# Turning the adjacency in 32x32 blocks on VectorE with strip moves by DMA, in a four-layer graph network

## The diff under test

VectorE now does all turning of the adjacency and of the probabilities, in blocks of 32x32, from `arow` into `blocks`. Within a 128x128 tile each block is then on the wrong partitions, so sixteen DMAs per row tile, all issued by SyncE, move strips of 32 partitions from `blocks` to `columns`. There is one buffer of each. ScalarE and VectorE split `columns` into the two float16 parts in `pT`, which now holds a whole row tile twice over. Layer 3 turns its tiles again instead of reading them from DRAM. The rows of x are no longer resident: each finished row goes to DRAM as it is and turned (by VectorE, with the strips put right by four DMAs), and comes back. In the prologue x is turned on TensorE as before, with a scale for each row, and six buffers instead of two take the adjacency for the row sums. The scores have four banks instead of three.

```diff
-        xrow = sb("xrow", [P, TILES, D])
-        arow = sb("arow", [P, 2, NP])
-        pT = sb("pT", [P, RING, 2, 512], F16)
+        arow = sb("arow", [P, 2, MAIN + SQ])
+        blocks = sb("blocks", [P, GROUPS, TILES, SQ])
+        columns = sb("columns", [P, GROUPS, TILES, SQ])
+        pT = sb("pT", [P, 2, BLOCKS, P], F16)
...
-        score_bank, turn_bank, out_bank, q_bank = bank[0:3], bank[3:5], bank[5:7], bank[7]
+        score_bank, q_bank, out_bank = bank[0:SCORE_BANKS], bank[5], bank[6:8]
...
# SyncE
-                def keep_turned(t, s):
-                def load_turned(t, s):
+            for t in range(TILES):
+                first_pass(t)
+            def move(l, t, s):
+                sp.wait_ge(flipped, l * TILES + t + 1)
+                if not isinstance(t, int):
+                    sp.sem_inc(flip_due, 1)
+                for h in range(2):
+                    at_least(sp, half_lo[h], l * TILES + t)
+                    if not isinstance(t, int):
+                        sp.sem_inc(flip_due, 1)
+                    for i in (2 * h, 2 * h + 1):
+                        for g in range(GROUPS):
+                            sp.dma_start(columns[g * SQ:(g + 1) * SQ, i, :, :],
+                                         blocks[i * SQ:(i + 1) * SQ, g, :, :]).then_inc(moved[h], 16)
+            def store_turned(l, t, s):
+                sp.wait_ge(x_flipped, l * TILES + t + 1)
...
+                for i in range(GROUPS):
+                    whole_tile = xt_dram[l, bass.ds(t, 1), :, i * P:(i + 1) * P].rearrange("a (g q) n -> (a q) g n", g=GROUPS)
+                    sp.dma_start(whole_tile, xt[i * SQ:(i + 1) * SQ, s, :].rearrange("p (g n) -> p g n", g=GROUPS))\
+                        .then_inc(xt_out[s], 16)
+            def fetch_turned(l, t):
...
+                sp.dma_start(blocks_flat[:, at:at + D], xt_dram[l - 1, t]).then_inc(x_back[t % X_RING], 16)
+                def body(t, s, l=l):
+                    move(l, t, s)
+                    if not (isinstance(t, int) and t >= LAST):
+                        load(l, t + 2, s)
+                    elif l < 3:
+                        load(l + 1, t - LAST, s)
+                    if l < 3 and not (isinstance(t, int) and t < BEHIND):
+                        store_turned(l, t - BEHIND, (s - BEHIND) % 2)
...
# TensorE
-                def turn_group(t, s, g):
-                        last = nc.tensor.transpose(b[:, n * P:(n + 1) * P], arow[:, s, k * P:(k + 1) * P], ident[:, :])
+                def aggregate(t, s, l=l):
+                    first = isinstance(t, int) and t == 0
+                    at_least(pe, out_taken, l * TILES + t - 1)
+                    if first and l:
+                        pe.wait_ge(v_lo, (l + 1) * TILES)
+                    for h in range(2):
+                        pe.wait_ge(half_lo[h], l * TILES + t + 1)
+                    for k in range(TILES):
...
+                            last = nc.tensor.matmul(out_bank[s][:, :], pT[:, s, ph * TILES + k, :], v16[:, k, vh, :],
+                                                    start=(k == 0 and ph + vh == 0), stop=(k == TILES - 1))
+                    last.then_inc(used, 1)
...
# ScalarE
+                def split_hi_of(t, s, l=l):
+                    factor = 2.0 ** P_BITS if is_attention[l] else ascale[:, 0:1]
+                    at_least(act, used, l * TILES + t - 1)
+                    for h in range(2):
+                        act.wait_ge(moved[h], (l * TILES + t + 1) * MOVED)
+                        nc.scalar.activation(half_of_pT(s, h), columns[:, 2 * h:2 * h + 2, :, :], ACT.Copy, scale=factor)\
+                            .then_inc(half_hi[h], 1)
...
# VectorE
+            def flip(l, t, s):
+                if is_attention[l]:
+                    dve.wait_ge(exps_done, (l - 1) * TILES + t + 1)
+                else:
+                    dve.wait_ge(a_in[s], a_loaded(l, t, s))
+                for h in range(2):
+                    at_least(dve, moved[h], (l * TILES + t) * MOVED)
+                dve.sem_inc(flip_taken, 1)
+                nc.vector.transpose(blocks[:, :, 0:TILES - 1, :].rearrange("p g k n -> p k g n"),
+                                    arow[:, s, 0:MAIN].rearrange("p (k g n) -> p k g n", g=GROUPS, n=SQ))
+                for c in range(len(TAIL_COPIES)):
+                    last = nc.vector.transpose(blocks[:, c, TILES - 1, :], arow[:, s, MAIN:MAIN + SQ])
+                last.then_inc(flipped, 1)
+                def split_lo_of(t, s, halves_=(0, 1), l=l):
...
+                    for h in halves_:
+                        dve.wait_ge(half_hi[h], l * TILES + t + 1)
+                        for i in (2 * h, 2 * h + 1):
+                            rows_i = slice(i * SQ, (i + 1) * SQ)
+                            nc.vector.scalar_tensor_tensor(pT[:, s, TILES:BLOCKS, rows_i], columns[:, i, 0:TILES - 1, :], factor,
+                                                           pT[:, s, 0:TILES - 1, rows_i], ALU.mult, ALU.subtract)
...
+                        nc.vector.scalar_tensor_tensor(third, columns[64:96, 2 * h:2 * h + 2, TILES - 1, :],
+                                                       factor if is_attention[l] else factor[64:96], third,
+                                                       ALU.mult, ALU.subtract).then_inc(half_lo[h], 1)
+                def rows(t, s, l=l):
+                    first, last = isinstance(t, int) and t == 0, isinstance(t, int) and t >= LAST
+                    if is_attention[l] and not is_tail(t):
+                        for c in range(CHUNKS):
+                            if c == 0 and not first:
+                                update(t - 1, 1 - s)
+                            take_scores(t + 1, 1 - s, c)
+                            if c == 2 and not last:
+                                query_low(t + 2, s)
+                            if c in (1, 2):
+                                split_lo_of(t, s, (c - 1,))
...
+                        row_max(t + 1, 1 - s)
+                        flip(l, t + 1, 1 - s)
+                        if l == 1 and not last:
+                            nonzero(t + 2, s)
+                        return
...
+                    if not last:
+                        flip(l, t + 2, s)
+                    if not is_tail(t):
+                        split_lo_of(t + 1, 1 - s)
+                    if not first:
+                        update(t - 1, 1 - s)
+                        normalise(t - 1, 1 - s)
+                        if l == 0:
+                            flip_x(t - 1, 1 - s)
```

More of the change, by code:

```diff
@@ L53, with is_tail @@
 RSQRT_D = float(D) ** -0.5
-FIRST, LAST = 2, TILES - 2
-PRESTAGED = 4
+FIRST, LOOP_END, LAST = 4, TILES - 4, TILES - 2
 TAIL_COPIES = (0, 32, 64)
-X_LOADS = 1 + len(TAIL_COPIES)
-def loaded(t, s):
-    return (t - s) * 8 + 16 * (len(TAIL_COPIES) if isinstance(t, int) and t == TILES - 1 else 1)
+SUM_SLOTS = 6
+SQ = 32
+PROJECTED = TILES // 3
+SUMMED_AT = (7, 14)
+GROUPS = P // SQ
+X_RING = 5
+X_EARLY = 13
+MOVES = 8
+def is_tail(t):
+    return isinstance(t, int) and t == TILES - 1
 def width(c):
     return min(512, N - 512 * c)
-def blocks(g):
-    return range(4 * g, min(4 * g + 4, TILES))
 def at_least(engine, semaphore, value):
@@ L85, in over_tiles, with per_slot @@
         body(t, t % 2)
-    with engine.Fori(FIRST, LAST - 1, 2) as t:
+    with engine.Fori(FIRST, LOOP_END - 1, 2) as t:
         body(t, 0)
         body(t + 1, 1)
-    for t in range(LAST, end):
+    for t in range(LOOP_END, end):
         body(t, t % 2)
+def per_slot(l, t, s, one=16, tail=None):
+    tail = one if tail is None else tail
+    layer = TILES // 2 * one + (tail - one if s == (TILES - 1) % 2 else 0)
+    return l * layer + (t - s) * (one // 2) + (tail if is_tail(t) else one)
 def graph_layers(nc, x, adj, w0, b0, wq1, wk1, wv1, wq2, bq2, wk2, bk2, wv2, bv2, w3, b3, out):
-    split_dram = nc.dram_tensor("split_weights", [6, P, 2 * KD * D], F16, kind="Internal").ap()
-    turned_dram = nc.dram_tensor("turned_adjacency", [TILES, P, 2, NP], F16, kind="Internal").ap()
+    split_dram = nc.dram_tensor("split_weights", [5, P, 2 * KD * D], F16, kind="Internal").ap()
+    x32_dram = nc.dram_tensor("x_rows", [3, TILES, P, D], F32, kind="Internal").ap()
+    xt_dram = nc.dram_tensor("x_turned", [3, TILES, P, D], F32, kind="Internal").ap()
     V0, V1, V2, V3, M1, M2 = range(6)
+    STORED = {V1: 0, V2: 1, V3: 2, M1: 3, M2: 4}
     LAYERS = range(4)
@@ L174, in graph_layers @@
[L174 to L181, removed]
+                 m16[:, :, :, :].rearrange("p h k n -> p (h k n)").bitcast(F32)]
+        blocks_flat = blocks[:, :, :, :].rearrange("p g k n -> p (g k n)")
+        columns_flat = columns[:, :, :, :].rearrange("p g k n -> p (g k n)")
@@ new lines, in graph_layers, with x_group, x_first @@
+        pT_whole = pT[:, :, :, :].rearrange("p s b n -> p (s b n)").bitcast(F32)
+        X_FIRST = (5, 5, 10)
+        def x_group(g):
```

(224 more changed lines are left out.)

975 lines of the change are left out of this document (374 added, 601 removed).

## What the kernel has to compute

```python
# x: [2708, 512]; adj: [2708, 2708], sparse and weighted; all float32
deg = max(count of adj != 0 in each row, 1)
# layer 0:  dis = (adj.sum(1) + 1e-8) ** -0.5
x = layernorm(x + ((dis[:, None] * adj * dis) @ x) @ W0.T + b0)
# layer 1:  attention, the logits multiplied by adj
x = layernorm(x + softmax((x @ WQ1) @ (x @ WK1).T * adj / sqrt(512)) @ (x @ WV1))
# layer 2:  attention, adj added twice to the logits (q, k, v have biases)
x = layernorm(x + softmax(q @ k.T / sqrt(512) + adj + adj) @ v)
# layer 3:  a = (adj + I) / deg
x = layernorm(x + relu((a @ x + x) @ W3 + b3))
```

## Baseline

| | us |
|---|---|
| median of 3 runs | 2519.12 (2515.39 to 2520.12) |
| profiled execution: its own time | 2522.46 |
| profiled execution: span | 2520.3 |
| TensorE busy (matmul) | 2423.3 (96%) |
| VectorE busy | 1247.0 (49%) |
| ScalarE busy | 594.2 (24%) |
| GpSimd busy | 111.1 (4%) |
| chain of waits: product with v, L592 | 36% |
| chain of waits: turning by TensorE, L571 | 6% |

### One profiled run, no edit

One profiled execution on the slowest core, in us unless ns is written; L12 is line 12 of the kernel. 1 busy time (PEld: TensorE's weight loads), 2 busy tenths in 40 slices (PEclk: granted clock), 3 DMA queues, 4 the chain that ended last, 5 costly groups with the idle time before them and its releaser, 6 DMA issues.

```text
span 2520.3 us, 37993 instructions
## 1 busy us (share of the span) xinstructions
PE 2423.3 (96%) x13948; PEld 1308.2 (52%) x13948; DVE 1247.0 (49%) x2254; ACT 594.2 (24%) x943; POOL 111.1 (4%) x193
## 2 busy tenths in 40 slices
PE   7197999999999999999999999999999999999998
PEld 4043555555555555555555555555555555544443
DVE  3886666664444444444444445555555554433323
ACT  2584222223222212222223222222222222300000
POOL 0110000002000000000001000000000000100000
PEclk9598999999999999999999999999999999999999
DMA  8674555541111111111111011111111111023332
GB/s 301 251 262 136 177 168 170 173 145 63 40 45 44 42 37 44 44 38 38 44 49 45 17 45 45 44 44 37 42 44 44 33 42 57 0 87 121 132 111 95
DMA packets 73917, 214.01 MB, mean 85 GB/s; under 512 B 6810, under 2 KB 40602, under 8 KB 67026
## 3 DMA queue, kind: packets, MB, share of 16 engines
q1 hardware_dynamic: 73150, 208.12, 24.8%
q0 software_dynamic: 720, 5.24, 0.5%
HBM read 170.83 MB, written 42.51 MB: 85 GB/s over the span
## 4 chain that ended last, share of the span: by engine, by line
PE 79%; issue 13%; DVE 4%; DMA 2%; ACT 0%; POOL 0%; SPq 0%; POOLq 0%; DVEq 0%
PE bank L592 36%; PE bank L619 24%; PE bank L571 6%; PE bank L553 6%; PE bank L602 5%; DMA arow<-in_adj 2%; DVE deg L856 2%; PE bank L501 1%; PE bank L539 1%; DMA v<-in_L_gnn_Wk 1%; DVE v L967 0%; DVE xmax L905 0%; PE bank L494 0%; DVE w L896 0%; DVE pT L896 0%
## 5 line engine op out<-in xcount | busy, mean ns | idle before, releaser
L592 PE MATMUL bank<-v,pT 128*128 128x512 f16 x4224 | 966.3, 380 | 3.6 <-DVE v L967 2.1
L592 PEld LDWEIGHTS bank<-v,pT 128*128 128x128 f16 x4224 | 413.7, 98 | 434.0 <-issue 3.3
L619 PE MATMUL bank<-xT,qT 128*128 128x512 f16 (+1 forms) x3168 | 631.1, 354 | 0.5 <-DVE qT L1005 0.5
L619 PEld LDWEIGHTS bank<-xT,qT 128*128 128x128 f16 x3168 | 293.2, 98 | 293.4 <-DVE qT L1005 1.0
L592 PE MATMUL bank<-v,arow 128*128 128x512 f16 x1408 | 304.1, 379 | 0.0
L984 DVE SCALAR_TENSOR_TENSOR pT<-bank,pT 128x512 f16<-128x512 f32 (+1 forms) x264 | 169.5, 642 | 223.8 <-ACT pT L751 223.8
L751 ACT ACTIVATE pT<-bank 128x512 f16<-128x512 f32 (+1 forms) x264 | 148.2, 561 | 555.2 <-PE bank L571 555.2
L553 PE MATMUL bank<-w,xT 128*128 128x512 f16 x1056 | 244.4, 382 | 9.5 <-DVE xT L955 9.0
L571 PE MATMUL bank<-ident,arow 128*128 128x128 f32 x1452 | 224.1, 273 | 11.7 <-DVE pT L984 10.8
L592 PEld LDWEIGHTS bank<-v,arow 128*128 128x128 f16 x1408 | 137.8, 98 | 166.1
L571 PEld LDWEIGHTS bank<-ident,arow 128*128 128x128 f32 x1452 | 180.8, 141 | 80.5 <-DVE pT L984 11.3
(11 more groups left out here) (129 smaller groups left out, 1224.3 us busy)
## 6 DMA issues: line engine op xcount, KB each, us to landing
arow<-in_adj SPq DMA_DIRECT2D x63, 768.0 KB, 4.2
arow<-in_adj SPq DMA_DIRECT2D x63, 586.0 KB, 3.8
arow<-turned_adjacency SPq DMA_DIRECT2D x22, 1408.0 KB, 6.2
arow<-in_adj SPq DMA_DIRECT2D x21, 1354.0 KB, 6.5
turned_adjacency<-pT SPq DMA_DIRECT2D x110, 256.0 KB, 2.5
xrow<-in_x SPq DMA_DIRECT2D x1, 5376.0 KB
out_x<-xrow SPq DMA_DIRECT2D x21, 256.0 KB
split_weights<-pT POOLq DMA_DIRECT2D x3, 1024.0 KB, 4.1
```

What stands on the lines that cost most here:

```text
L592: last = nc.tensor.matmul(out_bank[s][:, :], left, v16[:, k, vh, :], start=(k == 0 and ph + vh == 0), stop=(k == TILES - 1))
L619: last = nc.tensor.matmul(score_bank[c % 3][:, 0:w], qT[:, s, qh, k, :], xT[:, xh, k, 512 * c:512 * c + w], start=(n == 0), stop=(n == 3 * ...
```

## Expected

The prediction took TensorE to bound the kernel before nearly everywhere after the prologue. Attention layers -121, projections -20, layer 0 -37 and layer 3 +14 summed to -164 us, so 2355 us, between 2295 and 2455.

## Measured

The kernel now needs 5.0% more time.

The kernel after takes 2642.5 us, median of 4 runs (2639.65 to 2646.48), against 2518.24 us before: 4.96% slower (ratio 1.0496, 95% interval 1.0477 to 1.0514). The forecast was 2355 us, faster. The profiled execution of after has a span of 2641.9 us; TensorE is busy for 2307.6 us (87%, from 96%), VectorE for 1657.8 us (63%, from 49%).

A forecast was written before the change was run, and what follows sets the result against it.

The forecast's parts named there:

- The loop of layers 0 and 3: One-buffer loop of turning, half split, sixteen issues and landing: 14.8 us a tile; layer 0 -37 us, layer 3 +14.
- The way to be slower: If each small move costs 1 us of the queue: loop 23.5 us, time about 2740 us; chance of slower 0.14.
- Attention layers: Layers 1 and 2: transposes leave TensorE, scores and query hide turning and moves; 2.75 us a tile, 121 us saved.
- the lower figure that the prediction had from the chain of waits: Transposes' 6% of the chain of waits over 66 tiles: 2.3 us per row tile; 2.75 was taken.
- Projections: Layers 1 to 3: x turnings leave TensorE, 35 us, of which 20 counted as rows return through DRAM.
- The prologue: Before layer 0's product: stays bound by reading the adjacency; six buffers change little.

## Review

### Why the prediction was wrong

The main cause of the measured 2642.5 us: layers 0 and 3 became bound by a closed loop around one buffer, and sixteen small transfers issued one behind the other on SyncE's queue are its largest term. Turning a tile (3.2 us) waits until the strips of the tile before have landed; the moves wait for turning and for the first half of the low split (2.0); then come sixteen issues of 0.63 us (10.0) and a tail of 3.5 until the last strip has landed. That makes 18.8 us in the tile shown (median of the tiles 18.5 in layer 0 and 19.0 in layer 3) where TensorE's product needs 13.9. Layer 0 grew from 362.5 to 413.2 us and layer 3 from 311.4 to 432.5. With the same bytes moved in eight transfers instead of sixteen (strips misplaced) the kernel took 2420.6 us and a tile of layer 3 13.76 us. With the strips shared between two queues, and the adjacency load held until they had landed, it took 2480.55 us. With half the bytes in sixteen transfers (half of each strip left out) it still took 2590.53 us.

Point by point:

- **The loop of layers 0 and 3: right in form, wrong in size.** The prediction named this loop and made it 14.4 us, 14.8 with waits: turning 3.3, half split 1.7, sixteen issues at 0.43 us 6.9, landing 2.5. Measured in one tile: 3.2, 2.0, 10.0 and 3.5 (from the end of the last issue). The issue is the step that failed: it was priced at 6.9 us a tile and took 10.0, 3.1 us more, where the whole loop came out 4.0 us above 14.8. Its price was read from a 128-partition load from DRAM early in the trace of before (0.43 us); after, the adjacency load in the same loop still takes 0.42, but strips of 32 partitions from SBUF to SBUF follow one another at 0.63. Most of the rest is the tail, which coincides with GpSimd's transfers of x. Error on 44 tiles, by stages: layer 0 at +51 us instead of -37, layer 3 at +121 instead of +14, 195 us of the 287 by which the sum was off.
- **The way to be slower was the true one.** The prediction gave 1 us a move and 2740 us as the strongest way to be slower, at a chance of 0.14. At 0.63 us it came true in part. The margin was thin: before, layer 3 had no turning at all and took 14.2 us a tile, so a loop forecast at 14.8 was already above it, and whatever the loop took beyond 14.8 was added to the time in full.
- **Attention layers: the mechanism held, half of the gain did not arrive.** Without the transposes a tile takes 30.21 us instead of 32.61: 2.40 saved, where 2.75 was taken; the lower figure that the prediction had from the chain of waits, 2.3, was the better one. Of 44 x 2.40 = 106 us only 52 arrived. In the middle tiles scores and query hide the loop. At the first and the last tile of a layer little or nothing does: TensorE waits 9.03 and 11.25 us in layer 1 for the low split, which is 20.3 of the 24.1 us that layer 1 fell short of 22 x 2.40, and the product after the longer wait takes 15.78 us instead of 13.97.
- **Projections: nothing of 20 us arrived.** The transposes of x left TensorE, but rows now come back through DRAM: before the second projection of layer 1 TensorE stands still for 8.10 us, its weight load waiting for rows that come back turned and that ScalarE and VectorE then split (xT), and the three stages take 208.4 us instead of 206.6.
- **The prologue** stayed, as forecast: 208.0 us instead of 208.5 up to layer 0's first product, with six buffers instead of two.

The trace did not bear out a bound by VectorE: its turning takes 2.98 us, forecast at 2.9 from a row sum of 2.88. With a second buffer ahead of the moves in layer 3 alone, and VectorE as busy there as without it, that layer fell from 432.5 to 332.2 us, the kernel to 2545.97.

The Trainium skill, "DMA: Bandwidth & Descriptors", section "Issuing engines are not separate DMA queues", says that transfers of all issuing engines interleave on the same 16 DMA engines, and that issuing from several saves only the sequencers' time, which is usually small. The first half agrees with the trace: with half of the strips on ScalarE's queue and the adjacency load going out among them on SyncE's (2668.79 us for the kernel), it was 14.3 us from the first issue to the next turning, against 9.1 with the load held back. "Usually small" does not hold here: with the load held back on one queue the same step needed 13.4 us, so the second queue saved 4.3 us in the tile, 2.65 of it in issuing alone.

What stays open is the tail. On one queue with the adjacency load held back, fourteen strips of a middle tile of layer 3 land 2.0 to 2.3 us after their issue and the last two after 3.6 and 3.8, in flight together with the two transfers of x (256 KB each) that GpSimd issues for each tile. In layer 0 the tail was 1.73 us in a tile without those transfers and 3.62 in the next one with them. With half the bytes in each strip the tail in layer 3 was 2.7 us instead of 3.5. No run moved GpSimd's transfers alone, so that they are the cause is likely and not shown. Why an issue of a strip costs more than that of a load was not isolated either.

### What to carry to other kernels

Before a block is moved off the bound engine, write its new path as a loop from buffer to buffer and price every term by an instruction of the same kind: many small transfers cost their count, and a load's issue is no measure of a strip's. A loop priced at or above the bound engine's pace, here 14.8 us against 13.9, leaves no room, since each mis-sized term adds to the time in full. Here a second buffer, fewer and larger transfers, or a second queue with the large load held back opened it. And part of a saving per tile is lost at the ends of a stage, where nothing hides the longer way to the next engine.

### What the runs showed of the hardware

- The price of an issue did not go by bytes: 0.42 us for 1,354 KB of adjacency from DRAM; from SBUF to SBUF, in a row of issues, 0.63 for an 88 KB strip and for a 44 KB one, and 0.68 (5.46 / 8) for 176 KB of 64 partitions. Whether the shape, the direction or the place in a row makes the difference to the load was not separated.
- A large load issued on one queue while strips go out on another holds the strips up: 14.3 us instead of 9.1 from the first issue to the next turning, and 6.8 to 7.6 us to landing for the three strips issued behind it.
- A second queue can cost or save by what else is in flight: the same split took 2668.79 us with the load among the strips and 2480.55 with the load held back.
- Short idle times of TensorE came with a lower granted clock: on average 0.92 and 0.90 in layers 0 and 3 of after, against 0.98 and 0.97 where the loop was opened by two queues. In the tile of layer 3 shown the granted clock was 0.50 (the lower of the two levels, 1.2 GHz) from 2387.8 to 2391.2, right after a wait of 2.43 us, and 1.00 behind it. Not every wait did this: after the next one, of 3.09 us, the product took 13.97 us, as at full clock.
